# Routing logits and shared-expert products interleaved, token-shift products reordered, and the routing tail in batches of 9, 5 and 2 tiles

### What is the reference?

```python
# first mixture
shared = silu(xf @ w1) * (xf @ w3) @ w2
s = sigmoid(concat([xf, tf], -1) @ router_W)         # tf: the condition, the same for all tokens of a sequence
topk_idx = top_k(s + router_bias, 2)
gates = s_sel / (s_sel.sum(1) + 1e-9)
q = (shared + sum_k gates_k * (gelu(xf @ W1e[e_k]) @ W2e[e_k])) / 3
# token shift
xx = shift(q) - q
m = tanh((q + xx * maa_x) @ maa_w1)                  # 4 x 32
xw, xk, xv, xr = (q + xx * (maa_f + m_f @ maa_w2_f) for f in "wkvr")
r, k, v = xr @ W_r, xk @ W_k, xv @ W_v
w = exp(-exp(decay + tanh(xw @ decay_w1) @ decay_w2))
x = x + groupnorm(wkv6(r, k, v, w, faaaa)) @ W_o
# second mixture
t = gelu(cond @ W_proj + b_proj) @ W_u + x @ W_e
gate, e = top_k(softmax(t @ Wr + br), 2)
x = x + sum_k gate_k * (relu(t @ W1[e_k] + b1) @ W2[e_k] + b2)
```

### What was edited?

Front: w1 loads first on ScalarE's queue, the zeroing of the row buffer and x_tok move to SyncE's, w2 to ScalarE's; the bias has its own semaphore. TensorE alternates the four groups' logits with the four up-products of group 0, and the counts come behind the first down-product. VectorE does group 0's gated products ahead of the scores, and the rest of the routing in pieces between gated products. The last down-product is ordered in two halves. Token shift: the nine small vector loads move from GpSimd's queue, between its gathers, to SyncE's; r and k products of group 0 stand between its shift products, and the second group's differences behind the second shift. Tail: batches of 9, 5 and 2 tiles instead of 10, 4 and 2; the first batch is chosen, ranked and marked within the last rounds of the recurrence, its marks by VectorE instead of ScalarE; SyncE waits for the first slot's gathered rows before it loads the second slot's weights.

```diff
@@ front, sync @@
             sp.dma_start(rw[:], ...).then_inc(small_in, 16)
             x_group(0)
-            x_group(1)
-            sp.dma_start(w1[:], ...).then_inc(w_in[0], 16)
             sp.dma_start(w3[:], ...).then_inc(w_in[1], 16)
-            sp.dma_start(w2[:], ...).then_inc(w_in[2], 16)
+            x_group(2)
+            x_group(3)
+            sp.dma_start(t["x_tok"][:], d["x_rows"]).then_inc(x_in, 16)
+            sp.wait_ge(zeroed, 1)
+            sp.dma_start(d["rows1"]..., t["zero"]...).then_inc(cleared, 16)
             sp.wait_ge(owner_ready, 1)
             prefetch(sp)
@@ front, tensor @@
+            def last_down(g):
+                pe.wait_ge(y_out, g)
+                for pair in ((0, 2), (1, 3)):
+                    for cs in (range(C - 1), (C - 1,)):
+                        pe.wait_ge(hT_ready, g * C + cs[-1] + 1)
+                        for tt in pair:
+                            for c in cs:
+                                last = nc.tensor.matmul(yp[:, tt, :], hT[:, c, tt * P:(tt + 1) * P], w2[:, c, :],
+                                                        start=(c == 0), stop=(c == C - 1))
+                last.then_inc(y_ready, 1)
-            pe.wait_ge(small_in, 32)
-            ... (condition logits first)
+            pe.wait_ge(small_in, 16)
             for g in range(NG):
                 last = logits_of(g)
-            last.then_inc(logits_done, 1)
-            up(0, 0)
-            up(0, 1)
-            pe.wait_ge(both_ready, 1)
-            ... (counts)
-            for g in range(NG):
+                if g == NG - 2:
+                    condition_logits()
+                if g == NG - 1:
+                    last.then_inc(logits_done, 1)
+                up(0, g)
+            for g in range(1, NG):
                 for c in range(C):
-                    if g or c >= 2:
-                        up(g, c)
-                    if g and c == 0:
+                    up(g, c)
+                    if c == 0:
                         down(g - 1)
-            down(NG - 1)
+                        if g == 1:
+                            counts()
+            last_down(NG - 1)
@@ front, scalar @@
+            act.dma_start(w1[:], ...).then_inc(w_in[0], 16)
+            x_group(1)
             ... (cond_col, bias_rep)
-            x_group(2)
-            x_group(3)
-            act.dma_start(t["x_tok"][:], d["x_rows"]).then_inc(x_in, 16)
-            ... (rows1 zeroed)
+            act.dma_start(w2[:], ...).then_inc(w_in[2], 16)
...
-            act.wait_ge(summed, 1)
-            nc.scalar.activation(score[:], logits[:], ACT.Sigmoid).then_inc(score_ready, 1)
             for n in range(NG * C):
                 ...
+                if n == 2:
+                    act.wait_ge(summed, 1)
+                    nc.scalar.activation(score[:], logits[:], ACT.Sigmoid).then_inc(score_ready, 1)
@@ front, vector @@
+            gated(0, 0)
+            gated(0, 1)
+            gated(0, 2)
             scores()
             choose(0)
+            gated(0, 3)
             choose(1)
             nc.vector.tensor_tensor(both[:], onehot[:, 0], onehot[:, 1], ALU.add).then_inc(both_ready, 1)
-            gated(0, 0)
-            now, at = running_counts()
-            gated(0, 1)
+            gated(1, 0)
+            shared_rows(0)
+            now = running_counts()
+            gated(1, 1)
+            at = expert_ends(now)
+            gated(1, 2)
             rows_of_tokens(now, at)
-            gated(0, 2)
+            gated(1, 3)
             owners(at)
-            gated(0, 3)
+            gated(2, 0)
+            shared_rows(1)
             raw_gates()
-            gated(1, 0)
+            gated(2, 1)
             gates()
-            shared_rows(0)
-            for g in range(1, NG):
-                for c in range(1, C):
-                    gated(g, c)
-                if g + 1 < NG:
-                    gated(g + 1, 0)
-                shared_rows(g)
+            gated(2, 2)
+            gated(2, 3)
+            gated(3, 0)
+            shared_rows(2)
+            for c in range(1, C):
+                gated(3, c)
+            shared_rows(3)
@@ mix_and_project @@
         jobs = [("turn", 0, b) for b in range(B)]
-        for i in range(NI + 1):
+        pair = lambda kind, *at: [(kind, *at, c) for c in range(2)]
+        jobs += [("mix", 0)] + pair("shift", 0, 3) + pair("turn", 1) + pair("shift", 0, 1) + pair("r", 0) + pair("shift", 0, 0)
+        jobs += pair("k", 0) + pair("shift", 0, 2)
+        for i in range(1, NI + 1):
             jobs += [("mix", i)] if i < NI else []
-            jobs += [(x, i - 1, c) for x in "rk" for c in range(KC)] if i else []
+            jobs += pair("r", i - 1) + pair("k", i - 1) if i > 1 else []
             jobs += [("shift", i, f, c) for f in SHIFT_ORDER for c in range(KC)] if i < NI else []
...
         def _(sp):
+            for n, name in enumerate(names):
+                ...
+                sp.dma_start(vec_rows[n * KC:(n + 1) * KC, :], ...).then_inc(vec_in, 16)
...
-            gather(0)
-            for n, name in enumerate(names):
-                pool.dma_start(vec_rows[n * KC:(n + 1) * KC, :], ...).then_inc(vec_in, 16)
-            gather(1)
-            for i in range(2, NI):
+            for i in range(NI):
                 gather(i)
...
                     nc.vector.tensor_tensor(s, s, token_cols(i, 0), ALU.add).then_inc(shifted_ready, 1)
-                if i + 1 < NI:
+                    if i == 0 and n == 1:
+                        differences(1)
+                if 0 < i < NI - 1:
                     differences(i + 1)
@@ recurrence, tensor @@
-    BATCHES = ((0, 10), (10, 14), (14, NT))
+    BATCHES = ((0, 9), (9, 14), (14, NT))
...
+                if n == NT - 2:
+                    ranks(0)
                 outputs(n)
-        ranks(0)
         turn_yn(NT - 2)
+        turn_x(NT - 3)
         project(NT - 2)
-        turn_x(NT - 3)
-        turn_x(NT - 2)
         pe.wait_ge(y_taken, NT)
         router(NT - 3)
         hidden(NT - 3)
+        turn_x(NT - 2)
...
         router(NT - 1)
+        ranks(1)
         hidden(NT - 2)
-        ranks(1)
         hidden(NT - 1)
         ranks(2)
         table()
@@ recurrence, scalar @@
         x_columns(NT - 1)
-        row_marks(0)
         row_marks(1)
@@ recurrence, vector @@
+            if n == NT - 4:
+                dve.wait_ge(weights_done, 4 * (NT - 2))
+                choose_expert(0, 0)
             if n == NT - 3:
-                choose_expert(0, 0)
-            if n == NT - 2:
                 choose_expert(0, 1)
                 count_experts(0)
+            if n == NT - 2:
+                places(0)
+            if n == NT - 1:
+                row_marks(0)
         tokens(NT - 4)
         moments(NT - 1)
         residual(NT - 2)
-        places(0)
         late_row(NT - 3)
-        for kk in range(2):
-            choose_expert(1, kk)
+        choose_expert(1, 0)
+        tokens(NT - 3)
+        late_row(NT - 2)
+        choose_expert(1, 1)
         count_experts(1)
-        late_row(NT - 2)
-        tokens(NT - 3)
         residual(NT - 1)
         late_row(NT - 1)
+        places(1)
         for kk in range(2):
             choose_expert(2, kk)
+        count_experts(2)
         tokens(NT - 2)
-        count_experts(2)
-        places(1)
         tokens(NT - 1)
@@ program, sync @@
                     for b in range(RING2 - 1):
+                        if b == 1:
+                            sp.wait_ge(bufs["rows_in"][0], 16)
                         load_weights(nc, sp, t, bufs, "b_", b, b, ...)
```

More of the change, by code:

```diff
@@ L82, in front @@
         w_in = [sem(f"{n}_in") for n in ("w1", "w3", "w2")]
-        small_in, x_in, cond_in, zeroed, cleared = sem("small_in"), sem("x_in"), sem("cond_in"), sem("zeroed"), sem("rows_cleared")
+        small_in, bias_in, x_in, cond_in, zeroed, cleared = sem("small_in"), sem("bias_in"), sem("x_in"), sem("cond_in"), sem("zeroed"), sem("rows_cleared")
         cond_ready, logits_done, cond_taken, summed, score_ready = (
@@ L100, in _ @@
             x_group(0)
-            x_group(1)
-            sp.dma_start(w1[:], d["w1"].rearrange("(k p) n -> p k n", p=P)).then_inc(w_in[0], 16)
             sp.dma_start(w3[:], d["w3"].rearrange("(k p) n -> p k n", p=P)).then_inc(w_in[1], 16)
-            sp.dma_start(w2[:], d["w2"].rearrange("(k p) n -> p k n", p=P)).then_inc(w_in[2], 16)
+            x_group(2)
+            x_group(3)
+            sp.dma_start(t["x_tok"][:], d["x_rows"]).then_inc(x_in, 16)
+            sp.wait_ge(zeroed, 1)
+            sp.dma_start(d["rows1"].rearrange("(s p) c -> p s c", p=P),
+                         t["zero"][:].unsqueeze(1).to_broadcast([P, S1, D])).then_inc(cleared, 16)
             sp.wait_ge(owner_ready, 1)
@@ L183, in down, with condition_logits @@
                 last.then_inc(y_ready, 1)
-            pe.wait_ge(small_in, 32)
[L186 to L189, removed]
+            def condition_logits():
```

(100 more changed lines are left out.)

### What does the profiler show before the change?

One profiled execution on the slowest core, in us unless ns is written; L12 is line 12 of the kernel. 1 busy time (PEld: TensorE's weight loads), 2 busy tenths in 40 slices (PEclk: granted clock), 3 DMA queues, 4 the chain that ended last, 5 costly groups with the idle time before them and its releaser, 6 DMA issues.

```text
span 990.0 us, 15059 instructions
## 1 busy us (share of the span) xinstructions
PE 852.8 (86%) x4805; PEld 686.6 (69%) x4805; DVE 398.2 (40%) x1174; ACT 313.4 (32%) x839; POOL 255.9 (26%) x487
## 2 busy tenths in 40 slices
PE   4999799946699988899998871999999999999990
PEld 4466499732244546677777761999999899999990
DVE  0642334335675467777777664111111111111115
ACT  1110022211121275665565354232322322323320
POOL 1078112247300110322223211122222223223210
PEclk9999989985798999999999775999999999999995
DMA  7571079962100020000000005899999989999947
GB/s 249 198 254 60 23 247 351 353 204 85 49 1 0 1 65 1 1 12 12 12 11 13 17 16 199 306 355 337 343 344 324 344 334 332 348 342 334 351 144 260
DMA packets 75230, 178.94 MB, mean 181 GB/s; under 512 B 17983, under 2 KB 44946, under 8 KB 63026
## 3 DMA queue, kind: packets, MB, share of 16 engines
q1 hardware_dynamic: 56882, 142.21, 40.3%
q0 software_dynamic: 9744, 25.84, 7.4%
q10 hardware_dynamic: 8560, 10.36, 2.9%
HBM read 153.61 MB, written 24.77 MB: 180 GB/s over the span
## 4 chain that ended last, share of the span: by engine, by line
PE 40%; DMA 7%; ACT 6%; DVE 6%; issue 3%; POOL 2%; SPq 0%; ACTq 0%; DVEq 0%; POOLq 0%
PE b_yp L483 14%; PE b_hp L474 13%; DMA b_xr<-tokens,b_token 6%; PE wkv_pm L1115 3%; PE wkv_pa L1137 2%; DVE wkv_A L1526 2%; ACT wkv_rp L1334 1%; PE wkv_pz L1152 1%; ACT wkv_left L1386 1%; PE b_tp L463 1%; ACT wkv_yn L1372 1%; PE wkv_pf L1174 1%; PE wkv_py L1197 1%; DMA both<-picked 1%; ACT wkv_rfull L1381 1%
## 5 line engine op out<-in xcount | busy, mean ns | idle before, releaser
L513 ACT ACTIVATE b_hT<-b_hp,b_ba 128x128 f32<-128x128 f32 x376 | 102.1, 382 | 249.7 <-PE b_hp L474 249.7
L474 PEld LDWEIGHTS b_hp<-b_xT,b_wa 128*128 128x128 f32 x1504 | 178.1, 195 | 4.1 <-issue 1.8
L474 PE MATMUL b_hp<-b_xT,b_wa 128*128 128x128 f32 x1504 | 178.6, 278 | 1.2 <-DVE b_xT L524 1.2
L483 PE MATMUL b_yp<-b_wb,b_hT 128*128 128x256 f32 x752 | 169.9, 379 | 0.0
L483 PEld LDWEIGHTS b_yp<-b_wb,b_hT 128*128 128x128 f32 x752 | 139.3, 190 | 17.0
L574 POOL DMA_INDIRECT picked<-b_yo,b_dest x47 | 46.7, 994 | 253.6 <-DVE b_token L543 228.0
L524 DVE COPY b_xT<-b_tp 128x256 f32<-128x256 f32 x47 | 20.0, 425 | 165.2 <-PE b_tp L463 165.2
L533 DVE TENSOR_TENSOR b_yo<-b_yp,b_bb 128x256 f32<-128x256 f32 x47 | 20.0, 425 | 146.7 <-PE b_yp L483 146.7
L1115 PE MATMUL wkv_pm<-span,rate 128*128 128x512 f32 x128 | 61.6, 610 | 3.8 <-ACT wkv_right L1316 2.0
L1526 DVE COPY_PREDICATED wkv_A<-pick,wkv_pa 128x256 f32<-128x256 int32 x80 | 44.1, 552 | 43.9 <-PE wkv_pa L1137 41.8
L580 POOL DMA_INDIRECT b_xr<-tokens,b_token x47 | 45.6, 969 | 44.6 <-DVE b_token L543 30.5
(11 more groups left out here) (298 smaller groups left out, 1269.3 us busy)
## 6 DMA issues: line engine op xcount, KB each, us to landing
b_wa<-in_W SPq DMA_DIRECT2D x47, 1024.0 KB
b_wb<-in_W SPq DMA_DIRECT2D x47, 1024.0 KB
a_wa<-in_W1e SPq DMA_DIRECT2D x39, 256.0 KB, 3.6
a_wb<-in_W2e SPq DMA_DIRECT2D x39, 256.0 KB, 4.5
b_bb<-in_b SPq DMA_DIRECT2D x47, 128.0 KB
rows<-zero ACTq DMA_DIRECT2D x1, 4992.0 KB, 28.9
a_xr<-rows SPq DMA_DIRECT2D x39, 128.0 KB, 4.1
outs<-a_yo POOLq DMA_DIRECT2D x39, 128.0 KB, 3.9
```

The source lines that it names most:

```text
L474: last = nc.tensor.matmul(hp[b % 2][:, c // 4, c % 4, :], wa[b][:, k, c * P:(c + 1) * P], xT[b][:, k, :], start=(k == 0), stop=(k == KC - 1))
L483: last = nc.tensor.matmul(yp[b % 2][:, 0:D], hT[b][:, c, :], wb[b][:, c, :], start=(c == 0), stop=(c == C - 1))
L513: last = nc.scalar.activation(hT[b][:, c, :], hp[b % 2][:, c // 4, c % 4, :], ACT.Relu, bias=ba[b][:, c:c + 1])
```

### How fast was the old version?

| | us |
|---|---|
| median of 3 runs | 987.44 (984.98 to 989.34) |
| profiled execution, its own time | 991.61 |
| its span in the trace | 990.0 |
| TensorE matmul busy | 852.8 (86%) |
| TensorE weight load busy | 686.6 (69%) |
| VectorE busy | 398.2 (40%) |
| ScalarE busy | 313.4 (32%) |
| GpSimd busy | 255.9 (26%) |
| granted TensorE clock, mean | 0.923 |

### Did it help?

About level: a run takes 0.49% less time than it did.

| | before | after |
|---|---|---|
| median, us | 987.3 (983.63 to 990.93, 13 runs) | 983.09 (978.34 to 988.13, 13 runs) |
| ratio, 95% interval | | 0.9951 (0.9933 to 0.9969) |
| profiled execution, its own time | 991.61 | 980.73 |
| its span | 990.0 | 979.1 |
| VectorE busy | 398.2 | 402.1 |

The kernel is 0.49% faster by the ratio, about 4.8 us (the two medians differ by 4.2), where 11.3 us were forecast. The two profiled executions differ by 10.9 us, which is more than the kernels do: the one of before lies above all 13 timed runs of before, the one of after in the lower part of its own. A single pair of traces of this kernel misleads by some 6 us, so what follows uses eleven traces for the stages and timed runs for the parts.

A forecast was written before the change was run, and what follows sets the result against it. The prediction took GpSimd to bound the front and VectorE's own chain to limit the tail's list. Its three places lie in series, so their terms add: 987.4 + 6 - 12 - 5.5 = 976 us, range 968 to 984.

The forecast's parts named there:

- +6 at the front: Front: GpSimd becomes the bound, the stage ends about 4.5 us later, and a lower clock may cost another 1.5.
- -12 in the token shift: Token shift: sooner gathers and a vanishing VectorE wait sum to 13.5 us, of which 12 are taken.
- -5.5 in the tail: Tail: a sooner token list and a shorter first gather, taken as 5.5 us; ranks and marks may delay the loop's end.
- the list of each slot's tokens comes 4 us sooner: Tail: ScalarE's marks no longer hold up the token list, VectorE's chain becomes the limit; about 4 us sooner.
- the first gather of rows loses part of its wait: Tail: the first gather, 8.0 us, should lose part of its wait for the second slot's weights; no separate size.
- The 8.7 us wait ahead of the second group: Token shift: VectorE's wait for TensorE's r and k products at 265.3 us, 8.7 us, goes nearly whole.
- The other term, 4.8 us for sooner gathers: Token shift: moving nine small loads from ahead of the second group's gathers brings the first shift some 4.8 us forward.
- GpSimd became the bound: Front: with 57.6 us behind the list of rows, GpSimd ends at 124 to 125 us, the stage about 4.5 later.
- the places were forecast at 66 us: Front: the list of rows, which lets GpSimd start scattering, comes at 66 us instead of 46.
- TensorE, forecast to end near 114 us: Front: TensorE ends near 114 us, then idles over 10 us before the expert slots.
- The 1.5 us set aside for a lower clock: Front: after TensorE idles over 10 us, a lower clock in the expert slots may cost another 1.5 us.

### Why the prediction missed

It forecast 976 us, as the sum of +6 at the front, -12 in the token shift and -5.5 in the tail. The kernel takes 983.1 us. The direction was right; the gain was less than half of the forecast. The main cause of the measured gain is the token shift: with that stage put back the kernel took 1.0027 of before, against 0.9951 with it, 7.5 us. In the traces the stage is 7 us shorter on average (124.8 us in five of the new order, 131.7 in three of the old). With this part alone, though, the kernel took 0.9978 of before (0.9950 to 1.0005), 2 us less by that ratio and 4 by the medians; why it is worth less alone stays open. The front gives about 3 us back and the tail wins nothing.

**Tail, forecast -5.5: the step that failed.** The tail's part alone ran at 1.0012 of before (0.9991 to 1.0033). The prediction said that the list of each slot's tokens comes 4 us sooner and that the first gather of rows loses part of its wait for the second slot's weights. The list comes 256.3 to 258.0 us behind the recurrence's start in the traces of the new tail, and with the old one at 260.9, 260.4 and 255.7, the last where the clock had not sunk in the last rounds: some 2 us sooner on average, of which the clock may be a part. The gather landed in 6.5 us instead of 8.0, and in 7.0 with the whole change less SyncE's wait for the first slot's rows. That wait does bring the first slot forward: its products start 9.3 to 9.7 us behind the list in six traces with it, and 11.5 and 11.7 us in the two of the new tail without it, where they wait 2.0 us more for their own weights. What the prediction did not price is what the wait does to the second slot, which by the traces costs more than these 2 us. This is TensorE's timeline of the kernel after, and then with the wait taken out:

```profile
601.85 0.69 PE L493 MATMUL b_tp<-ident,b_xr 128*128 128x128 f32 x2 [10.38 <-DMA b_xr<-tokens,b_token]
603.14 6.18 PE L504 MATMUL b_hp<-b_xT,b_wa 128*128 128x128 f32 x32 [0.61 <-DVE b_xT L554]
609.16 0.38 PE L493 MATMUL b_tp<-ident,b_xr 128*128 128x128 f32 x2
612.71 6.52 PE L504 MATMUL b_hp<-b_xT,b_wa 128*128 128x128 f32 x32 [3.17 <-DMA b_bb<-in_b]
619.07 0.38 PE L493 MATMUL b_tp<-ident,b_xr 128*128 128x128 f32 x2
```
```profile
617.14 3.83 PE L504 MATMUL b_hp<-b_xT,b_wa 128*128 128x128 f32 x32 [0.73 <-DMA b_bb<-in_b]
620.81 0.38 PE L493 MATMUL b_tp<-ident,b_xr 128*128 128x128 f32 x2
621.03 3.62 PE L513 MATMUL b_yp<-b_wb,b_hT 128*128 128x256 f32 x16
624.49 3.73 PE L504 MATMUL b_hp<-b_xT,b_wa 128*128 128x128 f32 x32
```

The second slot's 32 products wait 3.2 us for weights and then take 6.5 us where the same products take 3.8: half the clock after the pause. In one of the six traces with the wait the clock stayed at 1.00 through the same pause; there the products took 3.8 us, and the third slot started 26.7 us behind the list, against 29.1 to 29.3 in the other five. From the list to the last result six traces with the wait take 359.8 to 363.1 us, mean 361.8, and five without it 354.8 to 359.5, mean 357.2 (the two of these with the new tail 357.1 and 357.5). By the traces the wait costs 4.6 us. The timed runs are not of one mind: taking it out moved nothing in the whole change (0.9951, 0.9952) and 4.1 us where seven products that nobody reads were added to keep TensorE busy ahead of the first group (0.9930, 0.9889). Its exact price stays open; no pair of runs shows it winning anything.

**Token shift, forecast -12: the second step that failed, by its size.** It had two terms. The 8.7 us wait ahead of the second group, forecast to go nearly whole, went: from the second group's mix product to the third's takes 26.6 to 27.6 us in four traces of the old order and 20.1 to 20.8 us in all seven of the new. The other term, 4.8 us for sooner gathers, did bring the first shift forward, to 22.9 to 23.9 us behind the stage's first gather from 27.4 to 27.9. It was taken as clear gain, and the r and k products put between the first group's shifts as free, since TensorE had idle time there. It had 8.1 us of 21.6, but at a low clock the products raised its busy time from 13.4 us to 27.0. From the first group's mix product to the second's takes 21.6 us in the old order at average clocks of 0.50 and 0.66, and in the new one 20.4 us at 0.90, 23.7 at 0.78 and 27.8 at 0.65. So by the traces the first group wins 1 us or loses 6. The clock falls from 1.00 to 0.50 within the first microseconds of the stage, while TensorE idles for its gathers, and it rises at another moment in each trace. In "TensorE: Matmul & The Clock Gate", section "What's actually happening", the Trainium skill says that the activity monitor runs free of the kernel, so that the same kernel measures another number of slow matmuls from run to run. The five traces of this order without added products agree as far as they go, at 0.65 to 0.90 in this stretch, though each is of another kernel. The whole stage takes 121.3 to 128.2 us against 130.8 to 132.9. The mean granted clock of a run goes with its time in the new order (correlation -0.70 over ten runs with this part alone) but in the kernel before as well (-0.81 over 29), so this stretch is not shown to be what spreads the runs. Nor did a timed test bear out that the low clock is what the stage lacks: with seven products that nobody reads ahead of the first group the kernel took 0.9930 of before, 2 us less and within the noise, and the kernel before won as much by them (0.9983). They brought the mean clock of the stretch to 0.98 in one trace and to 0.79 in another, so what the clock costs in the timed runs stays open.

**Front, forecast +6.** The mechanism held: GpSimd became the bound, as it had 57.6 us to do once it had the places of the rows before and 57.8 after. With its masks moved into the time in which it waits for those places, and nothing else, the kernel took 0.9818 of before, 13.2 us less than the whole change. The size was off: the places were forecast at 66 us and came at 61.6. The 64 narrow logit products, 13.8 us in one piece, took 3.55 and three times 1.85 us in four pieces; these 4.7 us would make up the difference, which no run tested. TensorE, forecast to end near 114 us, ended at 107.3. VectorE's last copy ended at 119.8 to 120.2 us in three of five traces with the old front and at 122.5 and 122.9 in the other two, so that the next stage started only 1.1 us later on average with the new one. With the front put back the kernel took 0.9919 against 0.9951: 3 us instead of 6. The 1.5 us set aside for a lower clock in the expert slots behind the longer pause show as 0.6 us, between the means of five traces of either front.

**The first pair of traces.** It gives +2.3 us up to the token shift, -11.6 in it, -2.8 from there to the list and +1.3 behind, 10.9 in all, close to the forecast of 11.3. That agreement is chance: the execution of before had a lowered clock in the recurrence's last rounds (13.6 us from the last tile but one's output to the last's; 13.5 and 10.6 in two other traces of the same instructions), and that of after met its clock early in the token shift.

### What carries over to other kernels?

Work moved into an engine's idle time has to be priced at the clock that it has there, and when the engine that ends a stage is sped up, the one that ends second needs its free work (here masks that depend on nothing) placed ahead of its wait. A wait that lets a small transfer pass ahead of a large one costs the large one's user as well. Where executions of one program spread by 1%, a change of half a per cent is read by leaving each part out and timing it, not from one pair of traces.

### What did the runs show of the hardware?

The 64 logit products of 128x8 took 216 ns each in one piece (13.80 us), and 16 of them between wide products 116 ns each (1.85 us), both at a granted clock of 1.00 and with the transfers at 386 to 402 GB/s; the first 16 of the new order, the first work of the kernel, took 222 ns each. No run here tells why.

Products that nobody reads kept TensorE busy for 12 to 13 of the 17.7 us ahead of the first mix product of the token shift, where it was busy 3.0 us without them. The mean granted clock of that stretch was then 0.72 and 0.73 in two traces, against 0.54 in the kernel after, and in one of the two the next stretch was still at 0.79.

The clock can also stay at half, or fall to it, while TensorE has no pause. In the whole change without SyncE's wait for the first slot's rows TensorE was busy, by the profile, without a break for 14 us of the token shift, at a granted clock of 0.50 throughout:

```profile
237.50:251.50 14.00, 14.00 (x22) 5.58 (x21) 8.96 (x11) 1.80 (x3) 6.76 (x7) 0.50 0.26 76
```

In the whole change with the front as before the clock stood at 1.00 from 236.0 to 239.0 us and at 0.50 from 240.0 to 246.0, though TensorE was busy all the time from 238.0 on. No run here tells why.

In "TensorE: Matmul & The Clock Gate", section "HAM oscillation — how this bites in real kernels", the Trainium skill describes pauses for transfers that put the clock back again and again. In five of the six traces with that wait of SyncE's the pause ahead of the second slot's products did so once: in the kernel after the granted clock was 1.00 as the pause of 3.4 us began and 0.50 behind it, and the products took 6.5 us. In the sixth it stayed at 1.00.
